# The expert stage of a token tower, written as a pipeline over pairs of chunks

## Chip, cores and metric

One core of a Trainium2 chip. The metric is the device time of one execution in microseconds; of the kernel before there are three runs, with a median of 1183.92 us (1178.87 to 1184.14), and one profiled execution of 1182.8 us, whose span from the first to the last instruction is 1180.9 us.

## What is computed

8192 tokens (8 sequences of 1024) of 128 features go through an embedding, an attention block and an expert block. The change touches the end of the attention block and the whole expert block. Per token, with `o` the unnormalised attention output and `h` the embedding:

```python
h2 = h + silu(o / sums) @ w_o + b_o                # output projection and residual
y = layernorm(h2)
probs = softmax(y @ router_w.T)                    # 64 experts
p, idx = top_k(probs, 2)
pos = position of the token among those that chose the same expert, in order of tokens
gate = sum over both choices of p where pos < 128  # capacity of an expert
out = h2 + gate * (gelu(y @ w1.T + b1) @ w2.T + b2)
```

All experts share one pair of weights, w1 (512 x 128) and w2 (128 x 512), so a token's experts matter only for its gate. The position needs a running count of choices per expert over all tokens before it. Matmuls are in f32, apart from the counts (bf16) and biases (three bf16 parts).

## The kernel before, in words

The stages follow each other, each in a block of its own: `embed`, `attend` (both written out), `finish`. In `finish` (from line 1181) the tokens go in 16 chunks of 512: four `TILES` of 128 tokens on the partitions. Four chunks (`WAYS`) make a round, and there are four rounds. A round has these steps, each over its four chunks:

- VectorE `divide` (L1467, o times half the inverse sum), ScalarE `tanh` (L1337), VectorE `silu` (L1474), TensorE `project` (bias L138, matmuls L1389), VectorE `residual` (L1485, adds h);
- VectorE `statistics` (L1492, L1498, L1501), GpSimd `root` (L1316, power -0.5), VectorE `norm` (L1507), TensorE `transpose_y` (L1402), ScalarE `copy_y_t` (L1342), TensorE `route` (L1411);
- VectorE `softmax` (L1517 maximum, L1519 shift; ScalarE Exp L1347; sum, reciprocal and normalising multiply L1525 to L1529), VectorE `choose` (L1539 the eight largest, L1545 their indices, L1550 cast, L1557 two one-hot equalities, L1563 their sum in bf16);
- TensorE `up` (L1424, four matmuls of 512 columns per chunk into two banks in turn), ScalarE `gelu` (L1354) behind each;
- TensorE `count` (L1286 to L1289, triangular and all-ones matmuls on the marks), VectorE `weigh` (L1572 to L1586, position, capacity, gate), TensorE `down` (bias L138, sixteen matmuls of 128 columns, L1434), VectorE `result` (L1597), ScalarE's queue `store` (L1360).

Each engine runs its own instructions in order and waits on semaphores. The order is written out by hand in the last lines of each engine's part. Three rounds run in a hardware loop (`Fori`) in which `count`, `weigh`, `down` and `result` of round `it` stand beside `project` to `up` of round `it + 1`; on TensorE:

```python
count(it, range(SLOTS)); down(it, (0,)); project(it + 1); count(it, range(SLOTS, WAYS)); down(it, (1, 2, 3))
transpose_y(it + 1); route(it + 1); up(it + 1)
```

So all four projections, norms and routings of a round stand ahead of its first up projection. Banks: `psF` takes the projection and every other up, `psT` the transposes, the other ups and (second half) the downs, `psR` the routing scores and counts; each exists twice (`SLOTS`), and chunks w and w + 2 share one. `wait_apart` is a wait helper for loops. GpSimd copies h2 to `h2_kept` (L1324), since the next round overwrites h2 before `result` reads it. SP loads the next round's o, inverse sums and h.

Of the kernel before, what the change touches and what calls it, by code (L numbers as in the profile page):

```python
# [25 lines left out]
P = 128  # L26
# [5 lines left out]
EXPERTS = 64  # L32
# [93 lines left out]


def wait_apart(engine, sem, n):

    engine.to_reg(n)  # L130
    engine.wait_ge(sem, 1)
    engine.wait_ge(sem, n)
# [1048 lines left out]
def finish(nc, c, h_rows, o_cols, inv_l, inputs, out):  # L1181
    ctx = ExitStack()
    with ctx:
        def ways(name, shape, dt=F32):
            return [ctx.enter_context(nc.sbuf_tensor(f"{name}{w}", shape, dt)) for w in range(WAYS)]
# [3 lines left out]

        def way_sems(name):  # L1190
            return [sem(f"{name}{w}") for w in range(WAYS)]
# [11 lines left out]
        var_eps = ways("c_var_eps", [P, TILES])  # L1203
        rstd = ways("c_rstd", [P, TILES])
# [7 lines left out]
        top_i = ways("top_i", [P, TILES, 8], U32)  # L1212
        top_f = ways("top_f", [P, TILES, 2])
        first = ways("first", [P, TILES, EXPERTS])
        second = ways("second", [P, TILES, EXPERTS])
# [5 lines left out]
        psT = [ctx.enter_context(nc.psum_tensor(f"c_psT{i}", [P, 2, BANK], F32)) for i in range(SLOTS)] * (WAYS // SLOTS)  # L1221
        psR = [ctx.enter_context(nc.psum_tensor(f"c_psR{i}", [P, 2, TILES * EXPERTS], F32)) for i in range(SLOTS)] * (WAYS // SLOTS)
        psF = [ctx.enter_context(nc.psum_tensor(f"c_psF{i}", [P, BANK], F32)) for i in range(SLOTS)] * (WAYS // SLOTS)
# [10 lines left out]
        h2_copied = sem("h2_copied")  # L1234
        stats_done = sem("stats_done")
        aggr_done = sem("aggr_done")
        eps_done = sem("eps_done")
        rstd_done = sem("rstd_done")
# [9 lines left out]
        prob_done = sem("prob_done")  # L1248
        top_done = sem("top_done")
        index_done = sem("index_done")  # L1250
        index_cast = sem("index_cast")
        hot_done = sem("hot_done")
# [5 lines left out]
        kept_prob_done = sem("kept_prob_done")  # L1258
        gate_done = sem("gate_done")
# [4 lines left out]
        res_stored = way_sems("res_stored")  # L1264
        RES_PRESET = 2 * WAYS

        with nc.Block() as block:
            @block.sync
            def _(sp):
                preset(sp, o_done, WAYS)  # L1270
                preset(sp, h2_done, WAYS)
                preset(sp, h2_copied, WAYS)
                preset(sp, res_done, RES_PRESET)
                preset(sp, carried, 1)
                for w in range(WAYS):
                    preset(sp, res_stored[w], 16)

        def count_chosen(pe, it, w):

            pe.wait_ge(chosen_done, it * WAYS + w + 1)  # L1280
            if w >= SLOTS:
                pe.wait_ge(carried, it * WAYS + w + 2 - SLOTS)
            for t in range(TILES):
                dst = psR[w][:, 1, t * EXPERTS:(t + 1) * EXPERTS]
                for u in range(t):
                    nc.tensor.matmul(dst, c["ones"][:, :], chosen[w][:, u, :], start=u == 0, stop=False)  # L1286
                nc.tensor.matmul(dst, c["later"][:, :], chosen[w][:, t, :], start=t == 0, stop=True)
            for u in range(TILES):
                last = nc.tensor.matmul(psR[w][:, 0, 0:EXPERTS], c["ones"][:, :], chosen[w][:, u, :],  # L1289
                                        start=u == 0, stop=u == TILES - 1)  # L1290
            last.then_inc(counted, 1)

        with nc.Block() as block:
            @block.sync
            def _(sp):
# [5 lines left out]
                with sp.Fori(0, ITERS - 1) as it:  # L1303
                    for w in range(WAYS):

                        sp.wait_ge(o_done, it * WAYS + w + 1 + WAYS)
                        load_outputs(sp, it + 1, w, o_cols, inv_l, inputs)
                        sp.wait_ge(h2_done, it * WAYS + w + 1 + WAYS)
                        load_h(sp, it + 1, w, h_rows, inputs)

            @block.gpsimd
            def _(pool):
                def root(r):
                    for w in range(WAYS):
                        pool.wait_ge(eps_done, r * WAYS + w + 1)
                        nc.gpsimd.tensor_tensor(rstd[w][:, :], var_eps[w][:, :], c["neg_half"][:, 0:TILES], ALU.pow).then_inc(rstd_done, 1)  # L1316

                def keep_h2(r):

                    for w in range(WAYS):  # L1320

                        pool.wait_ge(res_done, (r - 1) * WAYS + w + 1 + RES_PRESET)
                        wait_apart(pool, h2_done, r * WAYS + w + 1 + WAYS)
                        nc.gpsimd.tensor_copy(h2_kept[w][:, :, :], h2[w][:, :, :]).then_inc(h2_copied, 1)  # L1324

                root(0)
                keep_h2(0)
                with pool.Fori(0, ITERS - 1) as it:
                    root(it + 1)
                    keep_h2(it + 1)  # L1330

            @block.scalar
            def _(act):
                def tanh(r):
                    for w in range(WAYS):
                        act.wait_ge(o_done, r * WAYS + w + 1 + WAYS)
                        nc.scalar.activation(so[w][:, :], half_o[w][:, :], ACT.Tanh).then_inc(tanh_done, 1)  # L1337

                def copy_y_t(r):
                    for w in range(WAYS):  # L1340
                        act.wait_ge(y_t_done, r * WAYS + w + 1)
                        nc.scalar.activation(y_t[w][:, :], psT[w][:, 0, :], ACT.Copy).then_inc(y_t_copied, 1)  # L1342

                def exponentials(r):
                    for w in range(WAYS):
                        act.wait_ge(logit_shifted, r * WAYS + w + 1)
                        nc.scalar.activation(prob[w][:, :, :], logit[w][:, :, :], ACT.Exp).then_inc(exp_done, 1)  # L1347

                def gelu(r):
                    for w in range(WAYS):  # L1350
                        for k in range(FK):
                            act.wait_ge(up_done, (r * WAYS + w) * FK + k + 1)
                            src = psF[w][:, :] if k % 2 == 0 else psT[w][:, 0, :]
                            nc.scalar.activation(hid[w][:, k, :], src, ACT.Gelu, bias=c["b1"][:, k:k + 1]).then_inc(gelu_done, 1)  # L1354

                def store(r):
                    for w in range(WAYS):
                        act.wait_ge(res_done, r * WAYS + w + 1 + RES_PRESET)
                        at = w % PER_BATCH
                        act.dma_start(out[r * (WAYS // PER_BATCH) + w // PER_BATCH, :, at * TILES:(at + 1) * TILES, :],  # L1360
                                      res[w][:, :, :]).then_inc(res_stored[w], 16)

                tanh(0)
                copy_y_t(0)
                exponentials(0)
                gelu(0)
                with act.Fori(0, ITERS - 1) as it:
                    tanh(it + 1)
                    copy_y_t(it + 1)
                    exponentials(it + 1)  # L1370
                    store(it)
                    gelu(it + 1)
                store(ITERS - 1)
                for w in range(WAYS):
                    act.wait_ge(res_stored[w], (ITERS + 1) * 16)

            @block.tensor
            def _(pe):
                def project(r, alone=False):
                    for w in range(WAYS):  # L1380

                        if w >= SLOTS:
                            pe.wait_ge(h2_done, r * WAYS + w + 1 + WAYS - SLOTS)
                        elif not alone:
                            pe.wait_ge(gelu_done, ((r - 1) * WAYS + w + 1 + SLOTS) * FK)
                        add_bias(nc, c, psF[w][:, :], 3 * DIM, DIM)
# [52 lines left out]
                def count(r, ways_now):  # L1439
                    for w in ways_now:  # L1440
                        count_chosen(pe, r, w)
# [214 lines left out]
```

## Time and profile before

| stretch of the span, us | what | us | granted clock |
|---|---|---|---|
| 0 to 140 | embed | 140.0 | 0.87 |
| 140 to 954.2 | attend | 814.2 | 0.94 |
| 954.2 to 983.2 | finish, round 0 up to routing | 29.0 | 0.62 |
| 983.2 to 1000.2 | its up projections | 17.0 | 0.94 |
| 1000.2 to 1053 | first turn of the loop | 52.8 | 0.94 |
| 1053 to 1105 | second turn | 52.0 | 0.97 |
| 1105 to 1159.9 | third turn | 54.9 | 0.88 |
| 1159.9 to 1180.9 | last counts, downs, results | 21.0 | 0.97 |

Span 1180.9 us, profiled execution 1182.8 us. Busy over the whole span: PE 86%, DVE 81%, ACT 64%, POOL 18%. PE is TensorE, PEld its weight loads, DVE VectorE, ACT ScalarE, POOL GpSimd. A granted clock of 1.00 is 2.4 GHz, of 0.50 is 1.2 GHz. A matmul's recorded duration contains its pipeline, so the cost of a matmul is better read from one start to the next. An f32 matmul has two records.

### The profile page before, as it was taken

To read this page: it belongs to the slowest core of one execution; us is meant where nothing else is said; L and a number is where in the kernel's file an instruction comes from. 1 tells how busy PE (TensorE), PEld (TensorE's weight loads), DVE (VectorE), ACT (ScalarE), POOL (GpSimd) and SP (SyncE) were. 2 spreads that over 40 slices of the span, in tenths; PEclk is the share of its full clock that TensorE was granted. 3 is DMA by queue.
4 is the path that set the end of the run, shared out by engine and by line. 5 is a ranking of instruction groups with operands and counts; after the bars stand their busy time and mean duration, and the time that the engine had idled before them with its cause. 6 is when DMAs were issued, how large, how long until landed. Compare 5 with 4: busy or idle time off the path is not lost. (4 is left out here: it accounts for less than half of the span.)

```text
span 1180.9 us, 30081 instructions
## 1 busy us (share of the span) xinstructions
PE 1019.1 (86%) x12144; PEld 539.7 (46%) x12144; DVE 953.5 (81%) x1872; ACT 754.7 (64%) x1446; POOL 209.5 (18%) x317
## 2 busy tenths in 40 slices
PE   0586676579999999999999999999999849887988
PEld 0475565413444444444443434343443225746666
DVE  3567787788899899989888888888998257979784
ACT  1567567406878888788787777787878825142332
POOL 7668756220000000000000000000000010202020
PEclk9987778658999999999999999999999978989979
DMA  3124865350423323332342432522200240314011
GB/s 77 63 82 112 188 146 183 138 96 11 84 38 66 65 50 62 57 65 47 69 62 39 78 52 38 86 46 48 63 12 21 83 146 34 90 55 122 0 36 37
DMA packets 81334, 84.06 MB, mean 71 GB/s; under 512 B 23985, under 2 KB 58358, under 8 KB 81206
## 3 DMA queue, kind: packets, MB, share of 16 engines
q1 hardware_dynamic: 70710, 73.87, 28.4%
q0 software_dynamic: 2048, 4.20, 1.4%
q10 hardware_dynamic: 8448, 4.20, 1.2%
q8 instruction: 91, 1.49, 0.6%
q14 instruction: 37, 0.30, 0.1%
HBM read 47.73 MB, written 34.08 MB: 69 GB/s over the span
## 5 line engine op out<-in xcount | busy, mean ns | idle before, releaser
L1146 DVE TENSOR_REDUCE b_neg_max<-psM 128x1 f32<-128x1024 f32 x512 | 603.0, 1219 | 71.4 <-PE psM L1044 68.0
L1118 ACT ACTIVATE prob<-psS 128x512 f32<-128x512 f32 x1024 | 528.9, 604 | 160.9 <-PE psS L1064 160.9
L1044 PE MATMUL psM<-ks,qs 96*32 96x512 bf16 x4096 | 417.7, 393 | 18.5 <-PEq L907 14.7
L1064 PE MATMUL psS<-qs,ks 99*32 99x512 bf16 x4096 | 406.7, 382 | 10.6 <-DMA qs<-mpart_t 4.6
L1078 PE MATMUL psO<-prob,vs 128*17 128x512 f32 x2048 | 267.0, 592 | 0.2 <-ACT prob L1118 0.2
L1064 PEld LDWEIGHTS psS<-qs,ks 99*32 99x32 bf16 x4096 | 115.7, 96 | 211.3 <-ACT prob L1118 106.2
L1044 PEld LDWEIGHTS psM<-ks,qs 96*32 96x32 bf16 x4096 | 115.2, 97 | 175.5 <-DVE b_neg_max L1146 82.8
L939 POOL CAST mpart<-b_neg_max 128x16 bf16<-128x16 f32 x32 | 6.3, 196 | 638.9 <-DVE b_neg_max L1146 625.8
L1078 PEld LDWEIGHTS psO<-prob,vs 128*17 128x17 f32 x2048 | 60.8, 98 | 50.8 <-ACT prob L1118 1.1
L329 POOL DMA_INDIRECT emb<-in_table,idx x64 | 65.8, 1028 | 19.8 <-issue 14.6
L1342 ACT ACTIVATE y_t<-c_psT 128x512 f32<-128x512 f32 x16 | 9.6, 597 | 87.3 <-PE c_psT L1402 87.3
L1434 PEld LDWEIGHTS c_psT<-w_sb,hid 128*128 128x128 f32 x512 | 59.7, 192 | 0.5
L1434 PE MATMUL c_psT<-w_sb,hid 128*128 128x128 f32 x512 | 59.7, 275 | 0.0
L1424 PE MATMUL c_psF<-y_t,w_sb 128*128 128x512 f32 x64 | 40.0, 711 | 11.1 <-ACT hid L1354 11.1
L1316 POOL TENSOR_TENSOR c_rstd<-c_var_eps,neg_half 128x4 f32<-128x4 f32 x16 | 16.3, 1052 | 181.3 <-DVE c_var_eps L1501 181.3
L748 PE MATMUL a_psQK<-ident,qk 128*128 128x128 f32 x128 | 29.4, 413 | 20.2 <-DVE qk L462 20.2
L612 ACT ACTIVATE qk_full<-a_psQK,shift,gain 128x512 f32<-128x512 f32 x32 | 22.9, 772 | 32.6 <-PE a_psQK L748 32.6
L694 PE MATMUL a_psA<-ident,expo 128*64 128x128 f32 x64 | 10.7, 312 | 33.6 <-ACT expo L579 28.9
L1424 PE MATMUL c_psT<-y_t,w_sb 128*128 128x512 f32 x64 | 36.3, 651 | 0.0
L735 PE MATMUL a_psQK<-w_qkv,h_in 128*128 128x256 f32 x128 | 35.7, 429 | 0.0
L748 PEld LDWEIGHTS a_psQK<-ident,qk 128*128 128x128 f32 x128 | 24.7, 218 | 23.4 <-DVE qk L462 23.1
L353 POOL TENSOR_TENSOR qk<-qk_full,qk_part 128x1024 f32<-128x1024 f32 x14 | 33.2, 2394 | 12.2 <-ACT qk_part L619 12.2
(134 smaller groups left out, 1009.9 us busy)
## 6 DMA issues: line engine op xcount, KB each, us to landing
qk_parts<-qk_part SPq DMA_DIRECT2D x48, 256.0 KB, 2.5
qs<-qk_parts SPq DMA_DIRECT2D x192, 64.0 KB, 3.5
ks<-qk_parts SPq DMA_DIRECT2D x96, 128.0 KB, 4.2
o_cols<-ot SPq DMA_DIRECT2D x32, 256.0 KB, 4.1
qs<-mpart_t SPq DMA_DIRECT2D x384, 1.0 KB, 1.7
v_rows<-vrow SPq DMA_DIRECT2D x16, 272.0 KB, 2.2
vs<-v_rows SPq DMA_DIRECT2D x8, 544.0 KB, 6.2
h_rows<-h SPq DMA_DIRECT2D x16, 256.0 KB, 5.0
```

The lines of the kernel that those rows point to most:

```text
L329: nc.gpsimd.indirect_dma_start(out=emb[r % 2][w][:, t, :], out_offset=None, in_=table, in_offset=bass.IndirectOffsetOnAxis(ap=idx[w][:, t: ...
L353: nc.gpsimd.tensor_tensor(rest[w], full[w][:, :, :], part[0][w][:, :, :], ALU.subtract).then_inc(rest1_done, 1)
L612: last = nc.scalar.activation(full[w][:, a, :], psQK[w][:, a, :], ACT.Identity, bias=c["shift"][:, a:a + 1], scale=c["gain"][:, a:a + 1])
L735: last = nc.tensor.matmul(psQK[w][:, t // 2, (t % 2) * 2 * DIM:(t % 2 + 1) * 2 * DIM], sx_t[w][:, t * P:(t + 1) * P], c["w_qkv"][:, 0:2 * ...
L748: last = nc.tensor.transpose(psQK[w][:, a, t * P:(t + 1) * P], qk[w][:, t, a, :], c["ident"][:, :])
L1044: last = nc.tensor.matmul(psM[count % MRING][q * HP:(q + 1) * HP, n, :], qs[buf][0:DATA_ROWS, half, hh, at + q * HP:at + (q + 1) * HP], ks ...
L1064: last = nc.tensor.matmul(psS[unit % SRING][q * HP:(q + 1) * HP, :], ks[buf][0:ROWS, GH * gb + hh, tile * P + q * HP:tile * P + (q + 1) * HP],
L1078: last_mm = nc.tensor.matmul(psO[HP * hh:HP * hh + VW, :], vs[buf][:, tile, GH * gb + hh, :], prob[step % PRING][:, hh, :], start=tile == ...
L1118: nc.scalar.activation(prob[step % PRING][:, hh, :], psS[unit % SRING][:, :], ACT.Exp).then_inc(score_free, 1)
L1146: nc.vector.tensor_reduce(neg_max[e % 2][:, unit:unit + 1], psM[count % MRING][:, :, :], AX.XY, ALU.max, negate=True).then_inc(max_free, 1)
L1424: nc.tensor.matmul(dst, c["w1"][:, k * P:(k + 1) * P], y_t[w][:, :], start=True, stop=True).then_inc(up_done, 1)
L1434: last = nc.tensor.matmul(psT[w][:, 1, t * DIM:(t + 1) * DIM], hid[w][:, k, t * P:(t + 1) * P], c["w2"][:, k, :], start=False, stop=t == T ...
```

## The change

`finish` is rewritten; `embed` and `attend` stay. The loops go: everything is written out over 12 slots v = -3 to 8, and a slot works on the pair a = 2v, b = 2v + 1 and on later pairs; `real(u)` leaves out chunks that don't exist. The functions take one chunk u instead of a round.

- Within a slot up, gelu and down work on a and b, the transposes, routing, softmax and choice on a + 2 and b + 2, output projection, residual, statistics and norm on a + 4 and b + 4, divide and tanh on a + 6 and b + 6, result on a - 2 and b - 2.
- The norm goes to ScalarE (Identity with scale and offset); GpSimd makes the offset after its power; VectorE makes the negated mean.
- The probabilities aren't normalised; the gate is multiplied by the inverse sum instead.
- The choice: the entries 2 to 7 of the eight largest are overwritten with -2, `match_replace` replaces the two largest by -1, a comparison makes the marks. Index search, cast and equalities go.
- The count takes four matmuls over shifted ranges of the marks and four for the total, 8 instead of 14.
- `h2` has a ring of 6 instead of a copy. Banks: two for the ups (`psU`), two for the downs (`psD`), one for the projection of even chunks (`psP`; odd ones share `psD[1]`), one for the transposes (`psT`), two for scores and counts (`psR`).
- The output is stored from SP's queue, no longer from ScalarE's.

```diff
-def wait_apart(engine, sem, n):
...
-        h2 = ways("h2_", [P, TILES, DIM])
-        h2_kept = ways("h2_kept", [P, TILES, DIM])
+        h2 = ring("h2_", HELD, [P, TILES, DIM])
...
+                for v in SLOTS_V:                      # SP
+                    store(2 * v - 2)
+                    store(2 * v - 1)
+                    for u in (2 * v + 10, 2 * v + 11):
+                        if WAYS <= u < CHUNKS:
+                            sp.wait_ge(o_done, u - WAYS + 1)
+                            load_outputs(sp, u // WAYS, u % WAYS, o_cols, inv_l, inputs)
+                    for u in (2 * v + 8, 2 * v + 9):
+                        if WAYS <= u < CHUNKS:
+                            sp.wait_ge(h2_done, u - WAYS + 1)
+                            load_h(sp, u // WAYS, u % WAYS, h_rows, inputs)
...
+                    nc.gpsimd.tensor_tensor(offset[w][:, :], neg_mean[w][:, :], rstd[w][:, :], ALU.mult).then_inc(rstd_done, 1)
...
+                def norm(u):                           # ScalarE
+                        act.wait_ge(rstd_done, u + 1)
+                        for t in range(TILES):
+                            last = nc.scalar.activation(y[w][:, t, :], h2[u % HELD][:, t, :], ACT.Identity,
+                                                        bias=offset[w][:, t:t + 1], scale=rstd[w][:, t:t + 1])
...
+                for v in SLOTS_V:
+                    a, b = 2 * v, 2 * v + 1
+                    gelu(a, 0); gelu(a, 1); copy_y_t(a + 2); gelu(a, 2); gelu(a, 3); copy_y_t(b + 2)
+                    for k in range(FK):
+                        gelu(b, k)
+                    exponential(a + 2); exponential(b + 2); norm(a + 4); norm(b + 4); tanh(a + 6); tanh(b + 6)
...
+                def project(u):                        # TensorE
+                        if u >= 2:
+                            pe.wait_ge(h2_done, u - 1)
+                        if u % 2 and u >= 7:
+                            pe.wait_ge(res_done, u - 5)
...
+                def count(u):
+                        pe.wait_ge(chosen_done, u + 1)
+                        nc.tensor.matmul(dst[:, 1, :], c["later"][:, :], marks, start=True, stop=False)
+                        for t in range(1, TILES):
+                            nc.tensor.matmul(dst[:, 1, t * EXPERTS:], c["ones"][:, :], marks[:, 0:(TILES - t) * EXPERTS],
+                                             start=False, stop=t == TILES - 1)
...
+                for v in SLOTS_V:
+                    up(a, 0); up(a, 1); count(a); transpose_y(a + 2); up(a, 2); up(a, 3); count(b); transpose_y(b + 2)
+                    project(a + 4); up(b, 0); up(b, 1); route(a + 2); project(b + 4); up(b, 2); up(b, 3); route(b + 2)
+                    down(a); down(b)
...
+                def find_top(u):                       # VectorE
+                        dve.wait_ge(exp_done, u + 1)
+                        for t in range(TILES):
+                            last = nc.vector.max(top[w][:, t, :], prob[w][:, t, :])
+                        nc.vector.tensor_reduce(inv_sum[w][:, :], prob[w][:, :, :], AX.X, ALU.add).then_inc(sum_done, 1)
+                        nc.vector.memset(top[w][:, :, 2:8], -2.0).then_inc(top_cut, 1)
+                def choose(u):
+                            last = nc.vector.match_replace(marked[w][:, t, :], top[w][:, t, :], prob[w][:, t, :], -1.0)
+                        nc.vector.reciprocal(inv_sum[w][:, :], inv_sum[w][:, :]).then_inc(inv_sum_done, 1)
+                        nc.vector.tensor_scalar(chosen[w][:, :, :], marked[w][:, :, :], 0.0, None, ALU.is_lt).then_inc(chosen_done, 1)
...
+                for v in SLOTS_V:
+                    result(a - 2); result(b - 2); weigh(a); silu(a + 4); weigh(b); silu(b + 4)
+                    residual(a + 4); statistics(a + 4); shift(a + 2); aggregate(a + 4)
+                    residual(b + 4); statistics(b + 4); shift(b + 2); aggregate(b + 4)
+                    divide(a + 6); divide(b + 6)
+                    if v == SLOTS_V[0]:
+                        dve.wait_ge(sums_loaded, 16)
+                        nc.vector.reciprocal(sums[:, :], sums[:, :]).then_inc(sums_inverted, 1)
+                    find_top(a + 2); find_top(b + 2); choose(a + 2); choose(b + 2)
```

(Here calls that follow each other are put on one line, and names of engines are added as comments.)

## Rows read from the trace of the kernel before

**Rows 1.** Busy time by stretches: start:end, length, each engine's busy time, PEclk, DMA.
```profile
140.00:954.20 814.20, 755.30 (x10544) 336.33 (x10544) 684.04 (x776) 604.00 (x1161) 82.71 (x162) 0.94 0.33 68
...
1053.00:1105.00 52.00, 43.94 (x307) 32.29 (x306) 44.67 (x184) 19.58 (x30) 6.60 (x8) 0.97 0.24 71
```
**Rows 2.** Timeline of PE, second turn: start, duration, operation, [idle before <-releaser].
```profile
1052.96 0.19 PE L1287 MATMUL c_psR<-chosen,later 128*128 128x64 bf16 x1
...
1053.77 0.38 PE L138 MATMUL c_psT<-bias_parts,ones 65*128 65x512 bf16 x1
...
1057.56 0.38 PE L138 MATMUL c_psF<-bias_parts,ones 65*128 65x512 bf16 x1
...
1058.68 0.38 PE L138 MATMUL c_psF<-bias_parts,ones 65*128 65x512 bf16 x1
...
1080.11 0.63 PE L1402 MATMUL c_psT<-ident,y 128*128 128x128 f32 x4 [0.77 <-ACT y_t L1342]
1080.58 1.90 PE L1411 MATMUL c_psR<-router_sb,y_t 128*128 128x64 f32 x16
...
1090.57 1.59 PE L1424 MATMUL c_psF<-y_t,w_sb 128*128 128x512 f32 x2 [3.86 <-ACT hid L1354]
...
1095.89 1.12 PE L1424 MATMUL c_psF<-y_t,w_sb 128*128 128x512 f32 x2
...
1099.51 1.13 PE L1424 MATMUL c_psF<-y_t,w_sb 128*128 128x512 f32 x2
```
**Rows 3.** Timeline of DVE, second turn.
```profile
1054.39 2.50 DVE L1474 SCALAR_TENSOR_TENSOR so<-so,half_o 128x512 f32<-128x512 f32 x4 [6.04 <-ACT so L1337]
1056.81 0.42 DVE L1572 TENSOR_TENSOR before<-c_psR,carry 128x256 f32<-128x256 f32 x1
...
1058.65 0.41 DVE L1572 TENSOR_TENSOR before<-c_psR,carry 128x256 f32<-128x256 f32 x1
...
1070.00 3.18 DVE L1492 BATCH_NORM_STATS2 c_stat<-h 128x6 f32<-128x128 f32 x16
...
1074.06 0.38 DVE L1498 BATCH_NORM_AGGREGATE c_mv<-c_stat 128x2 f32<-128x6 f32 x4
...
1075.05 4.92 DVE L1507 TENSOR_SCALAR y<-h,c_mv,c_rstd 128x128 f32<-128x128 f32 x16
...
1084.98 0.42 DVE L1517 TENSOR_REDUCE c_neg_max<-c_psR 128x4 f32<-128x256 f32 x1
...
1089.78 2.12 DVE L1539 MAX8 top<-c_prob 128x8 f32<-128x64 f32 x16
1091.81 0.07 DVE L1545 MATCH_VALUE_LOAD top_i<-top,c_prob 128x8 f32 x1
...
1094.92 0.37 DVE L1550 CAST top_f<-top_i 128x8 f32<-128x8 uint32 x4
...
1099.22 2.49 DVE L1467 SCALAR_TENSOR_TENSOR half_o<-o_in,inv_in 128x512 f32<-128x512 f32 x4
```
**Rows 4.** Timeline of ACT, second turn: the load of Gelu's set and the first Gelu.
```profile
1088.54 1.28 ACT L1354 ACT_TABLE_LOAD   x1 [2.23 <-issue]
1089.83 0.69 ACT L1354 ACTIVATE hid<-c_psF,b_sb 128x512 f32<-128x512 f32 x1
```
**Rows 5.** Timelines of POOL and ACT in the embed stage, the same steps as in the change.
```profile
79.37 1.05 POOL L343 TENSOR_TENSOR a_rs<-a_rs,neg_half 128x4 f32<-128x4 f32 x1 [3.12 <-DVE a_rs L436]
80.50 0.20 POOL L345 TENSOR_TENSOR a_offset<-a_neg_mean,a_rs 128x4 f32<-128x4 f32 x1
...
85.63 1.63 ACT L591 ACTIVATE o_in<-h,a_offset,a_rs 128x128 f32<-128x128 f32 x4
```
**Rows 6.** Timeline of DVE at the end: the last result.
```profile
1176.97 1.12 DVE L1597 SCALAR_TENSOR_TENSOR res<-c_psT,gate,h_kept 128x128 f32<-128x128 f32 x4 [2.66 <-issue]
```
**Rows 7.** Timeline of PE in round 0, at low clock.
```profile
958.22 2.08 PE L1389 MATMUL c_psF<-w_o_sb,so 128*128 128x128 f32 x8 [3.38 <-DVE so L1474]
...
976.58 1.81 PE L1411 MATMUL c_psR<-router_sb,y_t 128*128 128x64 f32 x8
```

More of the change, by code:

```diff
@@ L1237, in finish @@
         eps_done = sem("eps_done")
+        root_done = sem("root_done")
         rstd_done = sem("rstd_done")
@@ L1263, in finish, with real, by_tile, projection @@
         res_done = sem("res_done")
-        res_stored = way_sems("res_stored")
-        RES_PRESET = 2 * WAYS
+        res_stored = [sem(f"res_stored{w}") for w in range(WAYS)]
+        def real(u):
+            return 0 <= u < CHUNKS
+        def by_tile(v):
+            return v.rearrange("p (t n) -> p t n", t=TILES)
+        def projection(u):
+            return psD[1] if u % 2 else psP
+        SLOTS_V = range(-3, PAIRS + 1)
         with nc.Block() as block:
@@ L1269, in _, with store @@
             def _(sp):
[L1270 to L1297, printed above, removed]
+                def store(u):
+                    if real(u):
+                        w = u % WAYS
+                        sp.wait_ge(res_done, u + 1)
+                        sp.dma_start(out[u // PER_BATCH, :, u % PER_BATCH * TILES:(u % PER_BATCH + 1) * TILES, :],
+                                     res[w][:, :, :]).then_inc(res_stored[w], 16)
                 sp.dma_start(sums[:, :], in_pieces(by_head(o_cols)[BATCH * HEADS - late_rows:, HD, :], piece)).then_inc(sums_loaded, 16)
@@ L1311, in _ @@
+                for w in range(WAYS):
+                    sp.wait_ge(res_stored[w], ITERS * 16)
             @block.gpsimd
             def _(pool):
[L1313 to L1324, printed above, removed]
@@ L1344, in exponentials @@
[L1344 to L1354, printed above, removed]
@@ L1356, in store @@
[L1356 to L1375, printed above, removed]
+                def tanh(u):
+                    if real(u):
+                        w = u % WAYS
+                        act.wait_ge(o_done, u + 1)
+                        if u >= WAYS:
+                            act.wait_ge(projected, u - WAYS + 1)
+                        nc.scalar.activation(so[w][:, :], half_o[w][:, :], ACT.Tanh).then_inc(tanh_done, 1)
@@ L1488, in statistics, with residual @@
-                def statistics(r):
-                    for w in range(WAYS):
-                        dve.wait_ge(h2_done, r * WAYS + w + 1 + WAYS)
+                def residual(u):
+                    if real(u):
+                        w = u % WAYS
+                        dve.wait_ge(projected, u + 1)
+                        dve.wait_ge(h_loaded[w], (u // WAYS + 1) * 16)
+                        nc.vector.tensor_tensor(h2[u % HELD][:, :, :], by_tile(projection(u)[:, :]), by_tile(h_in[w][:, :]),
+                                                ALU.add).then_inc(h2_done, 1)
@@ L1561, in choose @@
-                    for w in range(WAYS):
-                        dve.wait_ge(hot_done, r * WAYS + w + 1)
-                        nc.vector.tensor_tensor(chosen[w][:, :, :], first[w][:, :, :], second[w][:, :, :],
-                                                ALU.add).then_inc(chosen_done, 1)
-                def weigh(r, ways_now):
-                    for w in ways_now:
-                        n = r * WAYS + w + 1
+                        nc.vector.tensor_reduce(inv_sum[w][:, :], prob[w][:, :, :], AX.X, ALU.add).then_inc(sum_done, 1)
@@ L1599, in result @@
                                                                   op0=ALU.mult, op1=ALU.add)
                         last.then_inc(res_done, 1)
-                divide(0)
-                dve.wait_ge(sums_loaded, 16)
-                nc.vector.reciprocal(sums[:, :], sums[:, :]).then_inc(sums_inverted, 1)
-                silu(0)
-                residual(0)
-                statistics(0)
-                norm(0)
-                softmax(0)
-                choose(0)
-                with dve.Fori(0, ITERS - 1) as it:
-                    divide(it + 1)
-                    silu(it + 1)
-                    weigh(it, range(SLOTS))
-                    residual(it + 1)
-                    result(it, (0,))
-                    weigh(it, range(SLOTS, WAYS))
-                    result(it, (1,))
-                    statistics(it + 1)
-                    norm(it + 1)
-                    result(it, (2, 3))
-                    softmax(it + 1)
-                    choose(it + 1)
@@ L1624, in _ @@
-                weigh(ITERS - 1, range(SLOTS))
-                result(ITERS - 1, (0,))
-                weigh(ITERS - 1, range(SLOTS, WAYS))
-                result(ITERS - 1, (1, 2, 3))
+                for v in SLOTS_V:
+                    a, b = 2 * v, 2 * v + 1
+                    result(a - 2)
+                    result(b - 2)
+                    weigh(a)
+                    silu(a + 4)
+                    weigh(b)
+                    silu(b + 4)
+                    residual(a + 4)
+                    statistics(a + 4)
+                    shift(a + 2)
+                    aggregate(a + 4)
+                    residual(b + 4)
+                    statistics(b + 4)
+                    shift(b + 2)
+                    aggregate(b + 4)
+                    divide(a + 6)
+                    divide(b + 6)
+                    if v == SLOTS_V[0]:
+                        dve.wait_ge(sums_loaded, 16)
+                        nc.vector.reciprocal(sums[:, :], sums[:, :]).then_inc(sums_inverted, 1)
+                    find_top(a + 2)
+                    find_top(b + 2)
+                    choose(a + 2)
+                    choose(b + 2)
```

339 lines of the change are left out of this document (166 added, 173 removed).

## The prediction

> **What bounds the kernel now.** I read the busy shares first: TensorE 86%, VectorE 81% of the span, an average over three stages. The change touches only the last one, so the second view was the busy time by stretches. There the reader is to see that the written-out attention (140 to 954.2 us) keeps TensorE busy for 93% of its time, while in one turn of the expert loop (1053 to 1105 us, 52.0 us for four chunks) it is busy for 43.94 us and VectorE for 44.67 us [rows 1]: neither is full, and the sum is more than one stretch, so they wait for each other in turn. The timeline of TensorE in the same turn shows where: the transposes stand behind the norm and the copies, and the first up projections behind an idle time of 3.86 us, after which one pair takes 1.59 us instead of 1.12 us [rows 2]. Work that does not wait for this round's softmax (the next projection, residual, statistics) is all put ahead of that point, and nothing is left to fill it.
>
> **TensorE per chunk after the change.** Prices are start to start, so that waits stay out. Two counts 1052.96 to 1053.77, that is 0.40 us each; down with its bias 1053.77 to 1057.56, 3.79; projection with its bias 1057.56 to 1058.68, 1.12; transposes 1080.11 to 1080.58, 0.47; routing 1.90 for two, 0.95; four ups 1095.89 to 1099.51, 3.62 [rows 2]. The sum is 10.35 us, 20.7 us for a pair. The count goes from 14 matmuls to 8 with more columns each; I leave it at 0.40 us (bounds 0.2 and 0.6, 3 us either way over sixteen). All other matmuls stay the same in number and size.
>
> **VectorE per pair.** From the 44.67 us of four chunks go: the norm, 4.9 us (moved to ScalarE); the index search, 1091.81 to 1094.92, 3.1 us; the casts and the two equalities, which with the sum of the marks fill 1094.92 to 1099.22: of 4.3 us I take 1.3 for the sum, which is replaced one for one by the comparison, so 3.0 goes; the normalising multiply, four instructions of the same 256 columns at 0.34 us, 1.4. Together 12.4 us [rows 3]. New are sixteen match-and-replace, four memsets, four negations and four small multiplies of the gate. No row shows a match-and-replace. Its nearest row is the search, which like it takes a value load and a pass over 64 columns: 0.19 us each, 3.1 for sixteen. Bounds: the plain maximum, 2.12/16 = 0.13, below, twice the search, 0.39, above [rows 3]. The small ones at 0.1 to 0.2 give 1.6. So 44.7 - 12.4 + 4.7 = 37.0 us, 18.5 us per pair, with bounds of 17.2 and 20.7 (the comparison between half and the full 0.34 included).
>
> **ScalarE per pair.** Eight Gelus at 0.69 us, two copies, two tanh and two exponentials at that or less, eight Identity for the norm (1.63 us per four, read in the first stage) and two table loads of 1.28 us [rows 4, 5]: about 15 us. The norm's chain gains GpSimd's multiply: power and multiply take 1.33 us from start to end [rows 5]. The output stores leave ScalarE; before, their issue made 2.23 us of idle time ahead of the table load [rows 4]. On SP a store waits for a result at the head of a slot and has only that slot's loads behind it; those are for chunks that are divided more than a slot later, so I cost the move at nothing. GpSimd's copies of the residual go; that engine is idle around them.
>
> **The slot.** One slot is one pair. In TensorE's order: up, up, count a, transposes a+2, up, up, count b, transposes b+2, projection a+4, up, up, routing a+2, projection b+4, up, up, routing b+2, down a, down b. It takes 20.7 us if nothing is late. Three loops through the other engines have to fit into it.
> First, through VectorE: routing b+2 releases shift b+2 (2 x 0.42), aggregate (0.5 + 0.1 for the negation), two divisions (2 x 0.62), find_top (0.53 + 0.34 + 0.1, twice), choose (0.78 + 0.1 + 0.35, twice), two results (1.1 each), weigh a (1.84 + 0.2), silu a+4 (0.6): 12.0 us [rows 3, 6]; the projection it releases and what TensorE still has to do up to routing b+2 take 1.12 + 1.81 + 0.95 + 1.12 + 1.81 + 0.95 = 7.8. With two handovers of about 0.1 the loop is 20.0 us: 0.7 us inside.
> Second, ScalarE's own tail: its last Gelu ends with routing b+2; then load 1.28, two exponentials 0.8, two norms 3.3, two tanh 1.3, load 1.28: 8.0 us until the next Gelu can start (the way over shift, aggregate, GpSimd's 1.33 and norm b+4 is shorter, 7.2). TensorE meanwhile has two downs and an up, 8.5 us: 0.5 us spare, and 0.8 more before the third up needs the bank.
> Third, by the first loop's working the marks of a and b are ready 3 us and more ahead of their counts.
> So the slot is TensorE's 20.7 us. I add 0.3 us per slot for waits too small to place, 2.4 in eight.
> That loops are written out costs nothing in the sum: the attention stage is written out as well and keeps TensorE at 93% [rows 1]; bounds, a gain or a loss of 2 us in all.
>
> By the Trainium skill (ScalarE: Activation LUTs, section "What ACT_TABLE_LOAD costs", and its rule in "Table sets: the hidden batching unit" to batch by set) a switch of sets costs 2.66 us, the load and a drain, and this change makes two per pair where there were two per four chunks. Here the row shows 1.28 us, with the Gelu starting 0.01 us after it [rows 4]; by that the sum stands, by the page's figure, an estimate, the tail below would be 2.8 us longer per slot and the sum some 12 us larger, the second rival.
>
> **The fill.** Silu of chunk 0 releases the projection at 958.2 us as before, since the reciprocal of the late sums stands at the same place in VectorE's order. TensorE is at half clock there: 2.08 us for a projection and 1.81 us for a routing that takes 0.95 later [rows 7]. Residual and statistics 1.4 (statistics 3.18/4 [rows 3]) and aggregate 0.6: 962.3. GpSimd 1.5, norm 1.65, then chunk 1's norm: 967.5. In ScalarE's order the tanh of chunks 2 and 3 stand ahead of the copy of chunk 0: copy at 969.5. Transposes of 1 (1.1 at half clock), projection 2, routing 0, projection 3, routing 1: 978.1. VectorE then has shift, aggregate, divisions, find_top and choose, so the marks of chunk 0 stand at about 983.8 and count 0 starts there; ScalarE's norms, tanh and load end at 985.1, the first Gelu at 985.8 and the third up at 985.9. In a running slot that up starts 2.65 us after the slot's head, which is thus at 983.3. Some four us more at half clock cost 2: 985.3.
>
> **The sum.** From there TensorE has 16 x (0.40 + 3.79 + 3.62) = 125.0, 12 projections 13.4, 14 transposes and routings 19.9, together 158.3 us; waits 2.4; then the last result, 1.1, and the store: 1176.97 + 1.12 to the span's end at 1180.9 is 2.8 [rows 6]. 985.3 + 158.3 + 2.4 + 3.9 = 1149.9 us of span. The profiled execution took 1182.8 us with a span of 1180.9, so 1.9 us lie around it: 1151.8. That execution is 1.1 us under the median of the runs, 1183.92, so I say 1152.
>
> **Rivals.** *VectorE's loop binds* (17%). Its margin is 0.7 us, and it holds every operation that no row shows. At the upper bounds it grows by 2.2 us and by some 0.1 us more at a dozen waits that used to be grouped by four chunks: 23 us, 2 us over TensorE's in each of eight slots, 1152 + 16 = 1168. For it: the margin. Against: the new operations have near relatives of known price. Its own range is 1156 to 1185.
> *Set switches cost more than the load* (8%). If a switch holds ScalarE for twice the 1.28 us of the load, two make its tail 2.6 us longer, 1.3 us more than its cover: 8 x 1.3 = 10, 1162. This is the page's rule as it would act here. Against it, the Gelu right behind the load [rows 4].
> *TensorE starts each slot idle* (7%, slower). If ScalarE's tail (norm b+4, tanh, load, Gelu) outlasts the two downs, the third up waits; once that reaches the 3.86 us of idle time seen now, the clock falls to 1.2 GHz too, at about 2 us more per slot [rows 2, 7]. Eight times 6 us makes 48: 1200. It decides against the change from 31/8 = 3.9 us per slot on. For it: the norm has moved onto this very chain and in-order tanh stand between. Against: ScalarE would have to be over 5 us late where I find it on time with 1.3 us to spare.
> *That the projection does not run among the ups* because silu comes late is the first rival in another place: TensorE's wait would stand at the projection.
>
> **Chances and range.** Forecast 68%, with a range of its own of 1143 (no clock loss in the fill, no small waits, a count at half its price) to 1160. Below 1140 I see nothing. 1172 leaves out the slower case and the upper third of the first rival, some 13% with a little of the forecast below. A measurement tells 0.5%, some 6 us, from no change: faster than 1178 is the forecast, most of the first rival and the second, 0.89; within 0.5% 0.04; slower 0.07.
>
> **What would show it.** Right: no TensorE idle of over 1 us between 986 and the last down; granted clock 1.0 (2.4 GHz) throughout; first ups of neighbouring slots 20.7 to 21.5 us apart; VectorE's longest waits at shift b+2 and the counts; three quarters of ScalarE busy; results stored from SP. First rival: TensorE waits at the projection or at routing for VectorE, slots over 22 us. Third: TensorE waits for the Gelu at up a,2 and the clock falls in each slot. Wrong altogether: a match-and-replace over 0.4 us, or a fill that ends after 992.

## The result: 1142.4 us, 0.966 of the time before

The median is 1142.36 us (1140.62 to 1144.93) against 1183.87 us for the kernel before in the same runs: ratio 0.9661, 95% interval [0.9629, 0.9692]. The profiled execution took 1141.88 us with a span of 1140.0. First the whole finish, as one stretch of each kernel (stretch, length, busy time and instructions of each engine, granted clock, DMA share, GB/s): before, then after: its fill (up to the third up projection of slot 0), four full slots, and the whole.

```profile
954.21:1180.90 226.69, 187.79 (x1216) 139.53 (x1216) 181.13 (x737) 77.40 (x119) 26.43 (x32) 0.89 0.20 61
```
```profile
949.64:981.50 31.86, 16.88 (x76) 13.87 (x76) 22.43 (x95) 13.69 (x29) 5.57 (x8) 0.66 0.36 108
...
1021.98:1102.31 80.33, 80.33 (x562) 63.67 (x561) 70.88 (x327) 55.38 (x94) 10.76 (x16) 1.00 0.22 66
...
949.64:1140.00 190.36, 171.32 (x1120) 134.16 (x1120) 145.86 (x657) 111.84 (x191) 21.89 (x32) 0.93 0.25 73
```

Of the 40.9 us of span, 36.3 lie in the finish and 4.6 in its earlier start; of these 4.6 some 3.8 are not the change's work (see *The start* below). In the finish TensorE's idle time fell from 226.69 - 187.79 = 38.9 to 19.0 us, and its busy time by 16.5 us, although only 96 small count matmuls went and a count costs what it did. At full clock four ups take 3.44 instead of 3.62 us and a routing 0.84 instead of 0.95, which makes 4.7 us over 16 chunks; the rest, some 12 us by this estimate, is time at the lower clock, gone with the waits. In the four full slots TensorE is busy for 80.33 of 80.33 us at full clock. VectorE lost 35.3 us of work, and ScalarE took on 34.4; where two engines took turns [rows 1], one now never stops.

One slot of after, timeline of TensorE, against [rows 2]:
```profile
1021.98 1.88 PE L1423 MATMUL c_psU<-y_t,w_sb 128*128 128x512 f32 x4
1023.70 0.27 PE L1409 MATMUL c_psR<-chosen,later 128*128 128x256 bf16 x1
...
1024.09 0.63 PE L1391 MATMUL c_psT<-ident,y 128*128 128x128 f32 x4
1024.56 1.88 PE L1423 MATMUL c_psU<-y_t,w_sb 128*128 128x512 f32 x4
...
1027.15 0.38 PE L131 MATMUL c_psP<-bias_parts,ones 65*128 65x512 bf16 x1
1027.37 1.05 PE L1381 MATMUL c_psP<-w_o_sb,so 128*128 128x128 f32 x8
1028.26 1.88 PE L1423 MATMUL c_psU<-y_t,w_sb 128*128 128x512 f32 x4
1029.98 1.00 PE L1400 MATMUL c_psR<-router_sb,y_t 128*128 128x64 f32 x8
1030.81 0.38 PE L131 MATMUL c_psD<-bias_parts,ones 65*128 65x512 bf16 x1
...
1042.06 1.02 PE L1423 MATMUL c_psU<-y_t,w_sb 128*128 128x512 f32 x2
```
No line carries a wait, and 1042.06 - 1021.98 = 20.08 us is the slot. The same slot on VectorE, against [rows 3], and the end of the next one on ScalarE, against [rows 4]:
```profile
1024.29 0.42 DVE L1544 TENSOR_TENSOR before<-c_psR,carry 128x256 f32<-128x256 f32 x1 [0.92 <-PE c_psR L1414]
...
1026.34 0.68 DVE L1474 SCALAR_TENSOR_TENSOR so<-so,half_o 128x512 f32<-128x512 f32 x1
...
1034.68 0.42 DVE L1509 TENSOR_REDUCE c_neg_max<-c_psR 128x4 f32<-128x256 f32 x1 [0.67 <-PE c_psR L1400]
...
1039.00 0.21 DVE L1531 MATCH_REPLACE8 marked<-top,c_prob 128x64 f32<-128x64 f32 x1
1039.13 0.08 DVE L1531 MATCH_VALUE_LOAD marked<-top,c_prob 128x8 f32 x1
1039.20 0.21 DVE L1531 MATCH_REPLACE8 marked<-top,c_prob 128x64 f32<-128x64 f32 x1
```
```profile
1053.93 0.69 ACT L1350 ACTIVATE hid<-c_psU,b_sb 128x512 f32<-128x512 f32 x1 [0.17 <-PE c_psU L1423]
1054.63 1.28 ACT L1343 ACT_TABLE_LOAD   x1
1055.93 0.72 ACT L1343 ACTIVATE c_prob<-c_logit 128x256 f32<-128x256 f32 x2
...
1060.79 1.28 ACT L1350 ACT_TABLE_LOAD   x1
1063.21 0.69 ACT L1350 ACTIVATE hid<-c_psU,b_sb 128x512 f32<-128x512 f32 x1 [1.14 <-PE c_psU L1423]
```
Both wait for TensorE, not the reverse: VectorE twice in a slot, ScalarE 1.14 us behind its table load. The closest hand-over is silu a+4, which ends at 1027.02, 0.35 us ahead of the projection's first matmul on it. VectorE can be late by more than these 0.35 us, since the 0.92 us that it waits for the count lie ahead of them: 1.27 us together.

### The profile page after: what moved, and what is told of

The parts are those of the page before. It is cut to its first block and busy times, and to the rows that moved or that the text cites. A ratio compares the mean times of both kernels' runs of the same rounds, so it can differ in the third digit from the quotient of the medians.

```text
span 1140.0 us, 29425 instructions
## 1 busy us (share of the span) xinstructions
PE 1002.7 (88%) x12048; PEld 528.8 (46%) x12048; DVE 918.5 (81%) x1792; ACT 789.2 (69%) x1518; POOL 205.3 (18%) x317
## 5 line engine op out<-in xcount | busy, mean ns | idle before, releaser
L1057 PEld LDWEIGHTS psS<-qs,ks 99*32 99x32 bf16 x4096 | 113.3, 96 | 213.9 <-ACT prob L1111 100.7
L1037 PEld LDWEIGHTS psM<-ks,qs 96*32 96x32 bf16 x4096 | 112.7, 97 | 177.4 <-DVE b_neg_max L1139 80.4
L1071 PEld LDWEIGHTS psO<-prob,vs 128*17 128x17 f32 x2048 | 59.2, 98 | 52.3 <-ACT prob L1111 1.1
L1350 ACT ACTIVATE hid<-c_psU,b_sb 128x512 f32<-128x512 f32 x64 | 43.9, 688 | 46.1 <-PE c_psU L1423 46.1
L1423 PE MATMUL c_psU<-y_t,w_sb 128*128 128x512 f32 x128 | 62.5, 612 | 1.4 <-ACT hid L1350 1.4
L1436 PEld LDWEIGHTS c_psD<-w_sb,hid 128*128 128x128 f32 x512 | 59.7, 192 | 0.9 <-issue 0.3
L1436 PE MATMUL c_psD<-w_sb,hid 128*128 128x128 f32 x512 | 59.8, 275 | 0.0
L1312 POOL TENSOR_TENSOR c_rstd<-c_var_eps,neg_half 128x4 f32<-128x4 f32 x16 | 18.7, 1169 | 157.2 <-DVE c_var_eps L1502 157.2
L388 DVE TENSOR_TENSOR logit<-emb,cluster_b_sb 128x256 f32<-128x256 f32 x16 | 11.4, 737 | 27.7 <-DMA emb<-in_table,idx 24.1
```

What stands on the lines that cost most here:

```text
L1037: last = nc.tensor.matmul(psM[count % MRING][q * HP:(q + 1) * HP, n, :], qs[buf][0:DATA_ROWS, half, hh, at + q * HP:at + (q + 1) * HP], ks ...
L1057: last = nc.tensor.matmul(psS[unit % SRING][q * HP:(q + 1) * HP, :], ks[buf][0:ROWS, GH * gb + hh, tile * P + q * HP:tile * P + (q + 1) * HP],
L1071: last_mm = nc.tensor.matmul(psO[HP * hh:HP * hh + VW, :], vs[buf][:, tile, GH * gb + hh, :], prob[step % PRING][:, hh, :], start=tile == ...
L1350: nc.scalar.activation(hid[u % WAYS][:, k, :], psU[k % 2][:, :], ACT.Gelu, bias=c["b1"][:, k:k + 1]).then_inc(gelu_done, 1)
L1423: nc.tensor.matmul(psU[k % 2][:, :], c["w1"][:, k * P:(k + 1) * P], y_t[u % WAYS][:, :], start=True, stop=True).then_inc(up_done, 1)
L1436: last = nc.tensor.matmul(psD[u % 2][:, t * DIM:(t + 1) * DIM], hid[u % WAYS][:, k, t * P:(t + 1) * P], c["w2"][:, k, :], start=False, sto ...
```

## Experiments

**Is it the order or the operations?** First the loops of before written out, nothing else changed:
```
-                with dve.Fori(0, ITERS - 1) as it:
+                for it in range(ITERS - 1):
```


> The kernel before with its hardware loops written out, the order of work as it was. My theory (the gain is TensorE's filled idle time): within 4 us of 1184, since the order is the same. Rival (loop edges and their waits were the loss): clearly faster, up to the 41 us of the change.


1182.73 us, ratio 1.0001 [0.998, 1.0022]: loop edges cost nothing that these runs can tell (some 2.5 us either way). Then the new order with the old operations:
```
-                    norm(a + 4)          # ScalarE
+                    find_top(a + 2)      # VectorE: with index search, casts, equalities
+                    norm(a + 4)
```


> The changed kernel's order with the old operations: norm on VectorE, normalised probabilities, index search, cast and equalities, 14 count matmuls. Theory (TensorE bounds the slot only as long as VectorE's loop fits into 20.1 us): VectorE gets some 5 us more per slot where 1.3 us are spare, so slots of about 24 us and a time of about 1170 (1160 to 1180). Rival (the order alone makes the gain, the operations are hidden): 1142 to 1147. Second rival (the operations alone make it): about 1184.


1178.2 us, ratio 0.9968 [0.9947, 0.9988]: inside my range, though the slot is longer than I expected (below). And the old order with the new operations:
```
+                    norm_w(r, 0)         # ScalarE
+                    norm_w(r, 1)
+                    copy_w(r, 0)
...
-                    norm(it + 1)         # VectorE
```


> The loops of before, written out in their old order, with the new operations alone: normalization on ScalarE (each norm between the copies of the transposed chunks) with its mean times rate on GpSimd, choice by match_replace and one comparison, weights divided by their sum at the gate, count in 8 matmuls. Theory (order and operations pay only together, because in the old order the time is a chain of phases that TensorE, VectorE and ScalarE hand round by turns): the VectorE phases between routing and up projection lose some 1.3 us a chunk, but the normalization that moves to ScalarE lies on the same chain; per turn of 4 chunks 0 to 6 us go, of 4 turns: 1183 - (0 to 20) = about 1173, range 1160 to 1184. Rival (the operations alone are the gain, since the order alone gave 4 us of 41): 1140 to 1150.


1197.41 us, ratio 1.0136 [1.0111, 1.0161]: outside what either theory expected, and slower than before.

| | old operations | new operations |
|---|---|---|
| old order | 1182.7 | 1197.4 |
| new order | 1178.2 | 1142.4 |

Neither half carries the gain. The new order stands here for all that came with it: its banks, the ring of h2 and the stores on SP were not tried by themselves. In the old order the norm only moves along the same chain, to an engine on which one takes 0.39 instead of 0.30 us from start to start, and there it takes turns with the copies. The transposes then wait longer each: over the four rounds 24.5 us, against 15.4 in the written-out kernel. More of the work behind them runs at the lower clock: transposes and routings are busy for 42.4 instead of 36.0 us. Together that is 15.5 us, against 14.7 by the medians. This is read from the traces; no run takes it apart. The operations-alone kernel, TensorE's timeline and the stretch of its routing:
```profile
1025.28 0.63 PE L1418 MATMUL c_psT<-ident,y 128*128 128x128 f32 x4 [1.67 <-ACT y L1342]
1026.82 0.63 PE L1418 MATMUL c_psT<-ident,y 128*128 128x128 f32 x4 [0.91 <-ACT y L1342]
1028.84 0.93 PE L1418 MATMUL c_psT<-ident,y 128*128 128x128 f32 x4 [1.39 <-ACT y L1342]
1030.86 1.09 PE L1418 MATMUL c_psT<-ident,y 128*128 128x128 f32 x4 [1.08 <-ACT y L1342]
1031.73 6.93 PE L1427 MATMUL c_psR<-router_sb,y_t 128*128 128x64 f32 x32
```
```profile
1031.70:1038.40 6.70, 6.70 (x34) 6.70 (x33) 2.55 (x6) 3.13 (x5) 0.00 (x0) 0.50 0.01 2
```
Four routings take 6.7 us at clock 0.50, where two took 1.90 [rows 2], and they do so in all four rounds. The old operations meet the lower clock too, but in fewer rounds: the kernel before in its first round and in the loop's third turn, the written-out kernel in three rounds of four. The kernel before, TensorE's timeline in its third turn:
```profile
1132.11 1.09 PE L1402 MATMUL c_psT<-ident,y 128*128 128x128 f32 x4 [0.76 <-ACT y_t L1342]
1132.98 6.93 PE L1411 MATMUL c_psR<-router_sb,y_t 128*128 128x64 f32 x32
```
With the order alone the operations are off TensorE's chain but too many. The order-alone kernel, TensorE's timeline and stretches:
```profile
1063.70 2.07 PE L1369 MATMUL c_psP<-w_o_sb,so 128*128 128x128 f32 x8 [3.23 <-DVE so L1462]
1065.56 3.62 PE L1411 MATMUL c_psU<-y_t,w_sb 128*128 128x512 f32 x4
1068.98 1.36 PE L1388 MATMUL c_psR<-router_sb,y_t 128*128 128x64 f32 x8
1070.17 0.38 PE L131 MATMUL c_psD<-bias_parts,ones 65*128 65x512 bf16 x1
```
```profile
1063.50:1070.00 6.50, 6.30 (x19) 4.24 (x19) 3.95 (x12) 1.37 (x2) 0.00 (x0) 0.52 0.17 42
...
1057.19:1084.49 27.30, 23.64 (x154) 17.53 (x153) 22.90 (x93) 11.21 (x16) 2.39 (x2) 0.87 0.15 47
```
The slot is 27.30 us, 7.2 over after's. TensorE waits 3.23 us for silu, and the work behind it runs at clock 0.52: 6.47 us up to the next bias, where after needs 30.81 - 27.37 = 3.44. These 3.0 us are what I had not priced. Some 0.8 of the remaining 1.0 us pass ahead of the two counts, which wait for their marks.

**Does TensorE bind, and how much has VectorE to spare?** The bias matmuls of projection and down left out (b_o and b2 are then missing from the result):
```
-                        add_bias(nc, c, projection(u)[:, :], 3 * DIM, DIM)
...
-                        add_bias(nc, c, psD[u % 2][:, :], 4 * DIM, DIM)
```


> The changed kernel without the bias matmuls of projection and down (the output lacks b_o and b2). Theory (TensorE bounds the slot): four times 0.22 us less per slot, 7 us in all, 1135. Rival (another engine's loop already decides): 1141 to 1143.


1135.97 us, ratio 0.9607 [0.9564, 0.9649]; slots of 19.4 us. TensorE's timeline by stretches still has no idle time:
```profile
1025.00:1045.00 20.00, 20.00 (x143) 15.90 (x142) 18.39 (x84) 14.35 (x25) 2.79 (x4) 1.00 0.38 112
```
TensorE's work comes off the time, 0.67 us a slot, where four bias matmuls at 0.22 us would make 0.88. Extra work on VectorE, two memsets a slot and then six:
```
+                    if real(a):
+                        for i in range(2):          # or range(6)
+                            nc.vector.memset(idle[i][:, :], 0.0)
```


> After, with two memsets of 480 columns more on VectorE in each slot (0.50 us each by the run with six). Theory (TensorE sets the slot, VectorE has 1.36 us to spare): nothing changes, 1142.5, within 2 us; slots of 20.1 us. Rival (VectorE's loop sets the slot): 1.0 us in each of 6 or 7 slots, 1148.5 to 1149.5.


1143.15 us, ratio 0.9668 [0.9645, 0.969], slots of 20.08 us: no change.

> The changed kernel with six extra memsets of 480 columns on VectorE in every slot, behind the divisions, about 3.4 us. Theory (VectorE's loop has 1.3 us to spare): slots of some 22.2 us, 13 to 17 us more, about 1157. Rival (VectorE is off the path, it idles 2.1 us in a slot and the rest overlaps): under 5 us more. Rival (VectorE's loop is what decides already): 27 us more.


1151.63 us, ratio 0.9738 [0.9695, 0.9781]. That is 9 us more, not the 13 to 17 I expected. The slot is 21.71 us, 1.63 longer: 2.99 us of memsets (0.50 each, not the 0.57 I had taken) less 1.36 us of margin. TensorE's timeline and the slot:
```profile
1053.48 1.16 PE L1382 MATMUL c_psP<-w_o_sb,so 128*128 128x128 f32 x8 [1.37 <-DVE so L1475]
```
```profile
1049.15:1070.87 21.72, 20.35 (x143) 15.84 (x142) 20.46 (x89) 14.11 (x25) 2.78 (x4) 1.00 0.21 63
```
The wait stands at the projection, where the prediction had put this rival's, and one of 1.37 us leaves the clock at 1.00. Then a real operation in the memsets' place, the norm back on VectorE:
```
-                    norm(a + 4)          # ScalarE
+                    norm(a + 4)          # VectorE, behind find_top(a + 2)
```


> After, with the normalization back on VectorE (eight tensor_scalars of 0.385 us a slot, 3.08 us) behind each find_top, and all else as after. Theory: 3.08 less the two small operations that prepare the mean (some 0.13) less 1.36 us to spare = 1.6 us in each of 6 slots, so 1151 to 1153, with the clock up as in the run with 3 us of memsets. Rival (the order binds by VectorE's and TensorE's hand-overs, not by the sum of VectorE's work, so that it goes as far as the order alone did): slots of over 24 us, 1165 and more. Rival (the new choice and the count carry the gain, the normalization little): 1143.


1145.04 us, ratio 0.968 [0.9652, 0.9707]: the mechanism, but not the size I expected. The slot is 20.70 us, 0.62 longer. I had priced the norm by the recorded mean of one, 0.385 us; here a group of four takes 1.08 us, 1.01 to the start of the next operation, so eight add 2.02 to 2.16, less 0.16 for the negations, less 1.36: 0.50 to 0.64.

**Could ScalarE have held the slot (the third rival)?** Twelve Copies of 128x512 behind tanh b+6:
```
+                        for i in range(12):
+                            nc.scalar.activation(idle[i][:, :], c["w1"][:, 0:512], ACT.Copy)
```


> After, with twelve Copies of 128x512 more on ScalarE at the end of each slot, about 0.52 us each, 6.2 us. ScalarE has some 1.9 us to spare (1.14 us of waiting for TensorE in the slot and 0.8 elsewhere), so TensorE waits about 4.3 us in one piece at the third up projection of each slot. Theory A (a wait costs its length): slot 24.4 us, 6 or 7 slots, 1168 to 1172. Theory B (a wait of over 3 us is followed by a stretch at the lower clock, as in the run with the order alone): 2.5 to 3.5 us more in each slot, 1184 to 1195. Rival (ScalarE is slack throughout): 1142.


1184.82 us, ratio 1.0017 [1.0001, 1.0033]: theory B, and the whole gain is gone. TensorE's timeline and two stretches:
```profile
1036.27 3.78 PE L1427 MATMUL c_psU<-y_t,w_sb 128*128 128x512 f32 x4 [4.15 <-ACT hid L1351]
```
```profile
1036.27:1043.00 6.73, 6.73 (x26) 4.25 (x27) 2.03 (x7) 2.98 (x5) 0.00 (x0) 0.56 0.01 3
...
1036.27:1063.62 27.35, 23.20 (x140) 17.42 (x140) 18.12 (x82) 20.11 (x37) 2.78 (x4) 0.87 0.30 77
```
Of 7.27 us more per slot 4.15 are the wait. From the third up to the fifth passes 6.65 us instead of 28.26 - 24.56 = 3.70: 2.95 are the clock.

**Can it be better?** The fill's order on two engines: on ScalarE norm 0 and 1 among the tanhs and the copies ahead of norm 2; on VectorE each choice as soon as its exponential is there.
```
+                        shift(0)
+                        aggregate(2)
+                        find_top(0)
+                        choose(0)
+                        residual(3)
```


> After, with the fill reordered on two engines and nothing else: on ScalarE the first norms stand between the tanhs, and the second copy of transposed chunks ahead of later norms; on VectorE each chunk's choice comes as soon as its exponential is there, ahead of the next residual. In the fill TensorE waits 3.8, 3.0, 3.7 and 1.4 us for these steps. Theory: 3 to 4 us less, 1138.5 to 1139.5; the slots stay at 20.08. Rival (the fill is set by the chain of one chunk: normalization, transposition, routing, softmax, choice, count, so that reordering moves only who waits): 1142.


1139.35 us, ratio 0.9646 [0.9625, 0.9667]. From the load of the late sums to the head of slot 1 it takes 999.44 - 952.66 = 46.8 us instead of 1001.90 - 949.64 = 52.3; slots of 20.08. In its profile attention ended 2.7 us later, so the span shows 2.5 us of the 5.5, and the intervals of the medians overlap. Then both biases on GpSimd, with the reordered fill and without (names shortened, three of the added operations):
```
+    nc.gpsimd.tensor_tensor(h_in, h_in, over_tiles(b_o), ALU.add)
+    nc.gpsimd.tensor_tensor(gb, over_tiles(b2), gate, ALU.mult)
+    nc.gpsimd.tensor_tensor(h2, h2, gb, ALU.add)
```


> After, with the reordered fill and with the biases b_o and b2 taken from TensorE to the idle GpSimd: per chunk one addition of b_o to the loaded rows h_in ahead of the residual, one product gate times b2 and its addition to the held residual, 128x512 each; the eight bias matmuls of a slot (0.22 us each and more) go. Without the biases at all the slot was 19.41 us, so by the theory that TensorE binds: e8's 1139.4 less 6.4 = 1133, if GpSimd's six passes a slot (some 1.2 us each by its 128x1024 of 2.33 us, 7.0 us, beside 2.8 us of its own) stay hidden. VectorE keeps 1.36 - 0.67 = 0.7 us to spare. Rival (GpSimd's passes slow VectorE or come late for the residual): over 0.7 us a slot is lost, 1137 to 1150.


1148.17 us, ratio 0.97 [0.9673, 0.9726].

> After, with the biases moved to GpSimd in the same way, and the fill as it is. TensorE binds: 1136, as without the biases. Rival (GpSimd's passes slow VectorE or come late): 1140 to 1153.


1143.14 us, ratio 0.9678 [0.9655, 0.9701]. The rival, both times. With the reordered fill the first full slot takes 27.13 us, since TensorE waits in it for a Gelu and then runs at the lower clock; the next four take 19.4 to 20.8. TensorE's, GpSimd's and VectorE's timelines of that run:
```profile
1009.45 3.78 PE L1495 MATMUL c_psU<-y_t,w_sb 128*128 128x512 f32 x4 [3.85 <-ACT hid L1395]
```
```profile
1034.77 2.67 POOL L1322 TENSOR_TENSOR h_in<-h_in,wide 128x512 f32<-128x512 f32 x2 [9.31 <-DMA h_in<-h_rows]
```
```profile
1034.83 1.49 DVE L1623 SCALAR_TENSOR_TENSOR before<-before,chosen 128x256 f32<-128x256 f32 x1
1036.35 1.37 DVE L1626 TENSOR_TENSOR before<-before,c_prob 128x256 f32<-128x256 f32 x1
...
1039.17 0.68 DVE L1553 TENSOR_TENSOR h<-c_psP,h_in 128x512 f32<-128x512 f32 x1
```
GpSimd stood behind a load for 9.31 us, then worked beside the weighing, whose two operations took 1.49 and 1.37 us instead of 0.41 and 0.42; the addition from PSUM kept its 0.68. Without the new fill all slots are 19.4 to 20.5 us, and what they gain the fill loses: 54.1 instead of 52.3 us. Last, b_o alone, beside the results:
```
+                        pool.wait_ge(chosen_done, b + 1)
+                        add_to_h(a + 4)
+                        add_to_h(b + 4)
```


> After, with the reordered fill (whose run has its first full slot 46.8 us after the finish begins instead of 52.3) and with only b_o on GpSimd: one addition of 128x512 per chunk to the loaded rows, held back until the choice of the pair before is made, so that it falls beside the results, which VectorE reads from PSUM; b2 stays on TensorE. Theory (TensorE binds; two of the four bias matmuls of a slot are half of 0.67 us; no collision with VectorE, since in the run with all biases moved only VectorE's operations between two SBUF operands grew): 0.33 us in each of 7 slots less than the fill alone, 1137 (1135 to 1139), slots of 19.75 us. Rival (GpSimd's pass slows VectorE wherever it stands): slots of 20.1 and more, 1140 to 1146.


1140.87 us, ratio 0.9629 [0.9606, 0.9652]. This is above the 1135 to 1139 I expected and in the rival's range, though the rival's slots of 20.1 us did not come: slots fell to 19.80 us, but the fill is 48.9 us where the fill alone had 46.8. By slots and fill both are ahead of after, in one profile each; by the medians' intervals neither is told from it, and which of the two is the faster stays open.

## Why the prediction held, step by step

The mechanism held, the number less well. The sum, 1151.8 plus 1.1, is 1152.9 and not 1152; 1142.4 lies just under the forecast's own range of 1143 to 1160, and slots of 20.08 us under the 20.7 to 21.5 that it named as its sign. Some 3.8 of the 9.9 us by which the span came out short of its sum are luck, as far as the profiles show (*The start*).

- *TensorE's slot binds*: right. It was priced at 20.7 us and 0.3 of waits and is 20.08. Two ups cost 1.72 us, not the 1.81 of [rows 2], a routing 0.84, not 0.95: 4 x 0.09 + 2 x 0.11 = 0.58. No wait came. These 0.92 us in five full slots are 4.6 us, and the last two slots with their end 0.9 more: 5.5 us of the 9.9. The count, left at 0.40 us, takes 0.39.
- *VectorE fits*: right, with more room. 17.95 us busy per pair against 18.5; a match-and-replace costs 0.20 us from start to start, as the search that stood for it [rows 3]; 1.36 us to spare, by the memsets (0.92 + 0.35 = 1.27 by the rows), against 0.7.
- *ScalarE's tail*: right. From the last Gelu's end at 1054.62 to the end of the next load at 1062.07 it is 7.45 us, forecast 8.0, and the Gelu then waits for TensorE. The Trainium skill (ScalarE: Activation LUTs, section "What ACT_TABLE_LOAD costs") gives 2.66 us for a switch with its drain; here the load takes 1.28 us, starts 0.01 us after the Gelu and is followed by the exponential within 0.02. The measurement decides: 1.3 us a switch, and the second rival had no ground.
- *The fill*: right as a sum, in part by two misses that cancel. From the start to slot 1's head 52.1 us were forecast (slot 0 in it at 21.0), 52.26 came: with slot 0 at 20.08 us the fill before it is 32.2 us, forecast 31.1. TensorE is busy for only 16.88 of the first 31.86 us, at clock 0.66, and this is not a floor: another order takes 5.5 us off.
- *The start*: not in the sum, and the other 4.6 us of the miss. Attention's last store was issued at 947.09 us instead of 949.76, ahead of anything that was changed; across the profiles of all these kernels it falls between 946.3 and 950.1. These 2.7 us are chance as far as the profiles show. From there to the first load it is 2.55 instead of 4.45 us. Of these 1.9 us 1.1 are the store's landing, 2.1 instead of 3.2 us; it takes 2.0, 3.1 and 3.2 us in the three kernels in the old order and 2.0 to 2.5 in the others, so the order does not set it. From its landing to the load those three take 1.25 us and all in the new order some 0.5, so 0.8 us do go with the change. The old ones have one more block there, which presets semaphores; that this block is the cause was not tried.
- *Third rival*: its mechanism exists, its place is the third up as named, and its price was too low: 3 us of clock per slot, not 2. By the run with the copies (6.3 us of them on ScalarE, 4.15 us of wait) ScalarE would have to be some 2.1 us later for it to begin; I had found 1.3.

## What to carry to other kernels

When engines hand one chain round, fewer operations may buy nothing and a better order may buy nothing: price the slot that results from both, and look which engine's work fills it. Price an operation from one start to the next, not by its recorded duration. An engine is safe off the path by its margin at the one hand-over that is late next, so measure that with a few memsets before giving it work.

## What was not expected of the hardware

- A wait of TensorE of 3.23 or 4.15 us was followed by some 6.5 us at a granted clock of 0.52 to 0.56, near its lower level of 1.2 GHz, which cost another 3 us; a wait of 1.37 us was followed by 1.00. The length of one wait does not settle it: four waits of 0.40 to 0.77 us ahead of the transposes of the kernel before were followed by 1.00 in its second turn and by 0.50 in its third.
- Beside GpSimd's 128x512 operations some of VectorE's from SBUF to SBUF grew, two of 256 columns from 0.41 and 0.42 to 1.49 and 1.37 us and a negation of four columns from 0.17 to 0.77. Others from SBUF kept their time beside them (a sum over 256 columns 0.42, a silu 0.68), as did those that read PSUM. Why was not tried.
